# The left product on GpSimd in SBUF, and one more whole tile every fourth step

### Which function is being tuned?

```python
def _cin_forward(inputs, Ws, bs):          # inputs: (1024, 32, 64), gathered from 32 tables
    x0 = inputs; h = inputs; finals = []
    for i in range(2):
        z = jnp.einsum('bhd,bmd->bhmd', h, x0).reshape(batch, H * M, dim)
        out = jax.nn.relu(jnp.einsum('bcd,oc->bod', z, Ws[i]) + bs[i][None, :, None])
        if i == 0:
            h = out[:, :64, :]; finals.append(out[:, 64:, :])
        else:
            finals.append(out)
    return jnp.sum(jnp.concatenate(finals, axis=1), axis=-1)

e = jnp.stack([tbl_0[ids[:, 0]], ..., tbl_31[ids[:, 31]]], axis=1)
h = jnp.concatenate([_cin_forward(e, (W0, W1), (b0, b1)), dense_ctx], axis=1)
h = jnp.maximum(h @ W_top1 + b_top1, 0.0)
h = jnp.maximum(h @ W_top2 + b_top2, 0.0)
y = h @ W_top3
```

### Which lines change?

GpSimd makes the left product in place in `left_x`, in SBUF, at the end of every even step, out of `left_x` and `left_y`; the copy into PSUM on ScalarE and the multiplication on VectorE go. ScalarE's rounding of the left product moves from the end of the even step to the start of the odd one, ahead of the rounding of the first product. VectorE's subtraction now reads `left_x` and `left_high`, both in SBUF. The next `left_x` is loaded after that subtraction. In the step c = 3 the third product has two tiles in parts and two whole ones, as it had in c = 1 alone.

```diff
 def in_parts(u, c):
-    return SIZES[u] - (u == 2 and c == 1)
+    return SIZES[u] - (u == 2 and c % 2)
...
 # GpSimd
+            def left_product(n):
+                pool.wait_ge(left_x_loaded, (n + 1) * (16 * QUADS))
+                pool.wait_ge(left_y_loaded, (n + 1) * (16 * QUADS))
+                pool.tensor_tensor(left_x[:, :], left_x[:, :], left_y[:, :], ALU.mult).then_inc(left_made, 1)
...
                 low_part(m, 2, in_parts(2, c), prod[3])
+                if c % 2 == 0 and is_up_to(i, c, LAST - 2):
+                    left_product(i * 2 + (c + 2) // 2)
...
                 if n >= 2:
+                    left_product(0)
...
 # SyncE, in the steps (the same edit stands in the code before the loop)
-                    sp.wait_ge(left_copied, n)
+                    sp.wait_ge(left_split, n)
                     load_left(sp, n, left_x, 0, left_x_loaded)
                     sp.wait_ge(left_made, n)
...
 # ScalarE
-            def copy_left(n):
-                act.wait_ge(left_x_loaded, (n + 1) * (16 * QUADS))
-                if not known(n) or n > 0:
-                    act.wait_ge(left_split, n)
-                act.activation(lz[:, :], left_x[:, :], ACT.Copy).then_inc(left_copied, 1)
...
-                act.activation(left_high[HID:P, :], lz[HID:P, :], ACT.Copy).then_inc(left_rounded, 1)
+                act.activation(left_high[HID:P, :], left_x[HID:P, :], ACT.Copy).then_inc(left_rounded, 1)
...
                     copy_x(m + 2, b)
+                if b == 1 and is_up_to(i, c, LAST - 1):
+                    round_left(i * 2 + (c + 1) // 2)
                 round_split(m, 0, in_parts(0, c), p1_made, prod[1])
                 round_split(m, 3, in_parts(3, c), z4_made[0], z4)
-                if not first and b == 0 and is_up_to(i, c, LAST - 2):
-                    copy_left(i * 2 + (c + 2) // 2)
...
-                if b == 0 and is_up_to(i, c, LAST - 2):
-                    round_left(i * 2 + (c + 2) // 2)
...
 # VectorE
-            def left_products(n):
-                dve.wait_ge(left_copied, n + 1)
-                dve.wait_ge(left_y_loaded, (n + 1) * (16 * QUADS))
-                nc.vector.tensor_tensor(lz[:, :], lz[:, :], left_y[:, :], ALU.mult).then_inc(left_made, 1)
...
-                nc.vector.tensor_tensor(left_parts[:, :], lz[:, :], left_high[:, :].bitcast(F32),
+                nc.vector.tensor_tensor(left_parts[:, :], left_x[:, :], left_high[:, :].bitcast(F32),
                                         ALU.subtract).then_inc(left_split, 1)
...
-                if b == 1 and is_up_to(i, c, LAST - 1):
-                    left_products(i * 2 + (c + 1) // 2)
```

More of the change, by code:

```diff
@@ L194, in cin_mlp @@
         sums_made = sem("sums_made")
-        left_copied = sem("left_copied")
         left_made = sem("left_made")
@@ L433, in _ @@
             load_low(2, 2)
-            sp.wait_ge(left_copied, 1)
+            sp.wait_ge(left_split, 1)
             load_left(sp, 1, left_x, 0, left_x_loaded)
@@ L533, in step @@
                 round_split(m, 2, in_parts(2, c), p3_made, prod[3])
-                if first:
-                    copy_left(1)
                 round_split(m, 4, in_parts(4, c), z4_made[1], z4)
@@ L566, in _ @@
             write_groups(act, 1, 1, (3,))
-            copy_left(0)
             round_left(0)
@@ L762, in _ @@
             products_l0(0, 0, 1)
-            left_products(0)
             left_low(0)
```

### What did one profiled run look like?

How to read it: one execution, slowest core, us unless ns; L and a number is a source line. 1 busy time by engine, 2 the same in 40 slices (tenths; PEclk the granted TensorE clock), 3 DMA queues, 4 the chain that set the end, 5 groups by cost and what they waited for, 6 DMA issues and landing times.

```text
span 1960.0 us, 28766 instructions
## 1 busy us (share of the span) xinstructions
PE 1936.7 (99%) x7258; PEld 1363.8 (70%) x7258; DVE 1913.6 (98%) x1246; ACT 1729.8 (88%) x1959; POOL 1826.6 (93%) x646
## 2 busy tenths in 40 slices
PE   6999999999999999999999999999999999999999
PEld 3677777767767777776776776777777677677676
DVE  6999999999999999999999999999999999999995
ACT  5889999989988998998998999899899899889986
POOL 5999999999999999999999999999999999999883
PEclk9999999999999999999999999999999999999999
DMA  8988877777777777777777777787787777777730
GB/s 227 244 202 196 198 181 195 197 182 193 194 186 188 196 189 185 195 193 181 196 193 181 194 194 187 189 199 188 181 197 195 182 194 193 185 190 196 186 93 1
DMA packets 277281, 364.27 MB, mean 186 GB/s; under 512 B 116353, under 2 KB 116737, under 8 KB 277138
## 3 DMA queue, kind: packets, MB, share of 16 engines
q1 hardware_dynamic: 265634, 352.01, 72.5%
q0 software_dynamic: 8192, 8.40, 1.9%
q10 hardware_dynamic: 3440, 3.68, 0.7%
HBM read 347.02 MB, written 16.78 MB: 186 GB/s over the span
## 4 chain that ended last, share of the span: by engine, by line
PE 94%; SPq 1%; DVE 1%; DMA 1%; issue 1%; POOL 0%; ACT 0%; DVEq 0%; ACTq 0%
PE out L823 22%; PE out L848 21%; PE out L842 21%; PE out L841 21%; PE out L831 7%; PE out L825 1%; DMA xrep<-fields_dram 0%; SPq L261 0%; PE hrep L898 0%; SPq L246 0%; DMA emb<-in_tables,ids_sb 0%; DMA fields_dram<-emb 0%; SPq L265 0%; DVE prod L734 0%; PE xr L898 0%
## 5 line engine op out<-in xcount | busy, mean ns | idle before, releaser
L319 POOL TENSOR_TENSOR zl<-prod,zh 128x2048 fp32r<-128x2048 f32 (+2 forms) x384 | 1581.9, 4152 | 26.5 <-ACT zh L483 24.8
L841 PE MATMUL out<-zh,w1h 128*128 128x512 f32 x1888 | 736.7, 390 | 1.4 <-ACT relu L489 1.4
L842 PE MATMUL out<-zh,w1l 128*128 128x512 f32 x1888 | 736.7, 390 | 0.0
L483 ACT ACTIVATE zh<-prod 128x2048 fp32r<-128x2048 f32 (+2 forms) x384 | 665.2, 1732 | 23.8 <-DVE prod L728 11.2
L496 ACT ACTIVATE hrep<-out,b_sb 32x512 f32<-32x512 f32 (+1 forms) x768 | 496.1, 646 | 127.8 <-PE out L825 117.8
L848 PE MATMUL out<-zl,w1h 128*128 128x512 f32 x1888 | 566.1, 418 | 1.6 <-POOL zl L319 1.6
L823 PE MATMUL out<-prod,w_sb 128*128 128x512 f32 x1024 | 460.1, 592 | 0.6 <-ACT relu L513 0.6
L848 PEld LDWEIGHTS out<-zl,w1h 128*128 128x128 f32 x1888 | 354.2, 188 | 130.9 <-issue 61.0
L841 PEld LDWEIGHTS out<-zh,w1h 128*128 128x128 f32 x1888 | 354.8, 188 | 104.3 <-issue 29.7
L842 PEld LDWEIGHTS out<-zh,w1l 128*128 128x128 f32 x1888 | 354.5, 188 | 76.3
L823 PEld LDWEIGHTS out<-prod,w_sb 128*128 128x128 f32 x1024 | 193.6, 189 | 195.7 <-issue 185.4
(11 more groups left out here) (71 smaller groups left out, 734.9 us busy)
## 6 DMA issues: line engine op xcount, KB each, us to landing
rot_high<-fields_dram SPq DMA_DIRECT2D x512, 256.0 KB, 4.2
rot_low<-fields_dram SPq DMA_DIRECT2D x508, 256.0 KB, 6.2
xrep<-fields_dram SPq DMA_DIRECT2D x252, 128.0 KB, 2.6
left_x<-fields_dram SPq DMA_DIRECT2D x254, 64.0 KB
left_y<-fields_dram SPq DMA_DIRECT2D x254, 64.0 KB
fields_dram<-emb SPq DMA_DIRECT2D x506, 32.0 KB, 4.6
emb<-in_tables,idx POOLq DMA_INDIRECT x244, 3.5
w_sb<-in_w SPq DMA_DIRECT2D x1, 1024.0 KB, 6.1
```

Of the source, the lines that this page charges most:

```text
L319: pool.tensor_tensor(zl[u][:, 0:size, :], product[:, 0:size, :], zh[u][:, 0:size, :].bitcast(F32), ALU.subtract).then_inc(zl_made[u], 1)
L483: act.activation(zh[u][:, 0:size, :], product[:, 0:size, :], ACT.Copy).then_inc(zh_made[u], 1)
L841: nc.tensor.matmul(out1[:, :], w1h[:, k, :], zh[u][:, t, :], start=start and t == 0, stop=False)
L842: nc.tensor.matmul(out1[:, :], w1l[:, k, :], zh[u][:, t, :], start=False, stop=False)
```

### How long did it take before?

| | before |
|---|---|
| median of three runs | 1961.91 us (1961.3 to 1962.78) |
| the profiled execution: own time, span | 1961.8 us, 1960.0 us |
| PE busy | 1936.7 us, 99% |
| VectorE (DVE) busy | 1913.6 us, 98% |
| GpSimd (POOL) busy | 1826.6 us, 93% |
| ScalarE (ACT) busy | 1729.8 us, 88% |
| the chain that ended last | PE 94% |
| TensorE's granted clock | 1.000 |

### What was expected?

GpSimd was taken to bound the loop nearly alone: about 1.1 us of added work plus 0.5 us of waiting made 1.6 us a turn, over 30.5 turns 49 us, giving 2010 us, between 1988 and 2036 us.

### What happened to the run time?

Slower: a run takes 3.4% more time than it did.

The changed kernel takes 2027.24 us (median of four runs, 2026.83 to 2028.49) against 1961.86 us before: the ratio is 1.0335 with a 95% interval of 1.0323 to 1.0347, so it is slower by 65 us. The profiled execution took 2028.49 us with a span of 2026.7 us, at a granted clock of 1.000.

The account below looks back on a forecast made before the run.

Parts of the forecast that it names:

- the work added to GpSimd: GpSimd, per turn of four steps: two left products add 2.65 us, one tile less saves 1.10; less 0.46 idle, about 1.1.
- the term for the new wait: GpSimd waits after its two gathers (2.36 us) for ScalarE's roundings (2.50 us plus hand-overs): some 0.25 us, twice a turn.
- the 30.5 turns that were counted: Turns of four steps taken to lengthen by 1.6 us each; the last six steps, without gathers, were left out.
- another risk, VectorE holding GpSimd up in the loop: VectorE's subtraction with two SBUF inputs holds GpSimd up in the loop: about 2035 us; no chance of its own given.
- The loss comes from GpSimd's product: Experiments' theory: GpSimd's product lengthens the four-step turn, about one half by its own work, one half by the ring's waits.
- GpSimd bounds the loop nearly alone: In the loop GpSimd's own work sets the pace; its large subtractions wait only 0.46 us per turn of four steps.
- VectorE's subtraction with two SBUF inputs falls into the gathers: In the loop VectorE's subtraction for the left product was expected beside GpSimd's gathers, with no time added for it.

### Why it came out slower, and where the prediction was off

The forecast was 2010 us, within 1988 to 2036; measured were 2027 us. The way was right, and so was the size of the work added to GpSimd; of the 65 us the forecast had 48, and the step that missed is the term for the new wait, because the path that sets the turn was another than the one it followed. A turn of four steps grew by 2.15 us, from 59.30 to 61.45 us, where 1.6 us were forecast; the 30.5 turns that were counted held. That the time still lies in the range is partly luck: the upper end of 2036 us stands next to the 2035 us named for another risk, VectorE holding GpSimd up in the loop, which did not come.

- *The loss comes from GpSimd's product.* Shown. With the product cut to 16 of 512 columns and everything else as changed, the kernel took 1966.2 us; with the full product 2027.2 us. That is the main cause: 61 of the 65 us stand and fall with the 1.3 us that each of 64 products takes on GpSimd. The 4 us that stay are TensorE's, which sets the turn again once the product is short: the added whole tile alone, without the move of the product, took 1965.9 us against 1961.7 us.

- *The added work is 1.1 us a turn of four steps.* The size held. With the product moved ahead of GpSimd's third subtraction of the even step (and VectorE's subtraction reading PSUM, its value left out) GpSimd waited for nobody, and the turn was 60.44 us against 59.30 us: 1.14 us, and 1995.2 us in all. The Trainium skill has the price of such work, in "GPSIMD Engine Reference", section "Elementwise — side-by-side cycle accounting": 4497 ns on GpSimd for a `tensor_tensor` add of 2,048 fp32 elements and 2293 ns on VectorE. The trace agrees within 3%, with 4600 ns for GpSimd's subtractions and 2278 ns for VectorE's products of that size.

- *GpSimd bounds the loop nearly alone.* This was put wrongly, without harm to the sum. Taking a tile of 1.1 us a turn from GpSimd, without the move of the product, made nothing faster: TensorE's steps went on at 14.78 and 14.96 us, and GpSimd waited 0.86 us in an odd step instead. TensorE set the turn of 59.30 us, and the 0.46 us of GpSimd's waiting was its slack behind it. The sum used it as slack, so it came out right.

- *The new wait is 0.25 us, twice a turn.* This is the step that failed. It followed GpSimd's own path alone, on which GpSimd waits in the odd steps because it finishes its two gathers before ScalarE has rounded the left product and the first product. Those waits came, at about 0.3 us each, but the turn is set by a longer path, which the prediction left out. It is a ring through VectorE: GpSimd's product, ScalarE's rounding, VectorE's subtraction (idle 1.74 to 1.77 us before it), VectorE's whole sequence up to the next step's first product, ScalarE's rounding, GpSimd's three subtractions, and the next product. It takes 30.7 us for two steps, and GpSimd, a little quicker on its own path, waits in the even steps too. The trace has 22.1 us of such waits over 77 steps, 0.29 us in every step and 1.15 us a turn in place of 0.5. VectorE was spared a multiplication of 0.69 us, but it lost more than that in waiting for the left product. With the product earlier (and VectorE's subtraction reading PSUM) the waits went, and the time fell by 32 us. That GpSimd had some room left is seen where a tile of 1.10 us was put back on it in one odd step of the turn: the wait in the even step behind it went, and the turn grew by 0.89 us.

- *VectorE's subtraction with two SBUF inputs falls into the gathers.* It did. With a PSUM input in its place the kernel took 2027.4 us, no less. The Trainium skill says in "SBUF — State Buffer", section "Who interferes with whom", that a VectorE instruction with two SBUF inputs contends with a GpSimd instruction that reads SBUF, and that the order of issue decides which of them blocks. The runs agree where the two do meet: with the product moved earlier the subtraction came into GpSimd's third one, took 2.27 us in place of 0.69, and the kernel took 2010.6 us against 1995.2 us with a PSUM input. Near the end of the changed kernel a VectorE operation with two SBUF inputs came first, and GpSimd's subtraction beside it took 3.38 us in place of 2.41.

- *The second part of the change* gives GpSimd back 1.1 us a turn at TensorE's cost of 0.18. By itself it lost 4 us, since TensorE set the pace; beside the product on GpSimd, where TensorE's turn of 59.48 us is hidden behind 61.45, it gained 27 us (2054.0 us without it).

### What carries over to other kernels?

Before an operation moves to an engine, look for that engine's free time in one turn of the loop: here GpSimd had about 0.46 us in 59.30 us, and was given about 1.5 us net. Then follow the moved result around, through each in-order engine that takes it up, back to the engine that makes it: add up the work and the hand-overs on that way, and set the sum beside the engine's own work over the same steps. Here it was 30.7 us for two steps against 30.2 us of GpSimd's work, and the longer of the two set the turn. A result that several engines need early in a step is best made well ahead of the step's end; that was worth 17 us of the 65 with the real operands, and 32 us where VectorE did not meet GpSimd in SBUF.

### What did the runs show of the hardware that was not expected?

GpSimd's gather was slowed by VectorE's held subtraction: 1.26 us in place of 0.98 when the subtraction's last 0.4 us ran into the gather's start. The longer gather came in every pair of steps. Where the same subtraction, not held, began 0.7 us after a gather's start (1003.79 against 1003.10) and reached no more than 0.1 us into the next gather, the two took 0.98 and 0.94 us, as they do with a PSUM input in the subtraction.

A second SBUF input costs VectorE nothing by itself: its subtraction of 512 elements took 692 ns with one PSUM and one SBUF input and 692 ns with two SBUF inputs beside a gather. It became longer only beside GpSimd's own elementwise operations in SBUF, to 2.27 us.
